# Attention values taken less the class token's value, with the class key left only in the denominators

## The diff under test

The values are projected from `ztv`, which is `zt` less the class row's normalized input, so each is the value less the class value. As the weights of a softmax sum to one, the class value is added once, through `bout`. The third term of each weighing goes. The class key's exponentials are spread over partitions by a product with a table (`spread_pc`, once an image), turned by VectorE (`turn_pc`) and added to each group's denominator in `normal`. Group 0's normalization moves from step 8i+10 to 8i+12, behind `join_max`. The spread takes a place in the order of the two banks, ahead of the logits. The residual's first two uses of `bout` on GpSimd move into step 6. The class token's own weighing loses its third term too.

```diff
@@ plan and m_uses
-        plan("normal0", 10, 67)
+        plan("normal0", 12, 67)
...
+            if s == 3:
+                uses += [("pc", i - 1)]
             uses += [("lg", due("lg", k))]
@@ ScalarE
             def copy_zt(j):
                 m, full, free, n = m_of("zt", j)
                 act.wait_ge(full, n + 1)
-                act.activation(zt[:, :, :], m[:, :].rearrange("p (k t) -> p k t", k=KC), ACT.Copy).then_inc(free, 1)
+                act.activation(zt[:, :, :], m[:, :].rearrange("p (k t) -> p k t", k=KC), ACT.Copy).then_inc(zt_ready, 1)
+                act.wait_ge(ztc_ready, 2)
+                for kk in range(KC):
+                    last = act.activation(ztv[:, kk, :], m[:, kk * NP_:(kk + 1) * NP_], ACT.Identity, bias=nzc[:, kk:kk + 1])
+                last.then_inc(free, 1)
@@ VectorE
+            def turn_pc(i):
+                m, full, free, n = m_of("pc", i)
+                dve.wait_ge(full, n + 1)
+                dve.transpose(pct[:, :], m[:, 0:NP_]).then_inc(free, 1)
...
                 dve.wait_ge(o_turned, n)
-                step.done(dve.reciprocal(rec[:, :], ot_b[:, :, HD]))
+                if gr == 0:
+                    taken(dve, "pc", i)
+                step.done(dve.tensor_tensor(out=den[:, :], in0=ot_b[:, :, HD], in1=pct_b[:, :, gr], op=ALU.add))
+                step.done(dve.reciprocal(rec[:, :], den[:, :]))
...
             for k in range(LAST):
                 if k == 5:
...
+                    dve.tensor_tensor(out=bout[:, :], in0=bank[2][:, 0:D], in1=bout[:, :], op=ALU.add).then_inc(setup_dve, 1)
...
-                if due("normal0", k) is not None:
-                    normal(due("normal0", k), 0)
...
+                if s == 3 and has(i - 1):
+                    turn_pc(i - 1)
+                if due("normal0", k) is not None and k == 67:
+                    normal(B - 1, 0)
                 if k < 72 and due("lg", k) is not None:
                     copy_lgt(due("lg", k))
                 if s == 4:
                     if has(i):
                         join_max(i, 0)
+                    if due("normal0", k) is not None:
+                        normal(due("normal0", k), 0)
                     if has(i + 2):
                         stats_g(i + 2)
@@ TensorE
             def weigh(i, gr):
-                pe.wait_ge(pck_ready, 2 * i + c + 1)
...
-                for t in range(3):
+                for t in range(2):
                     for r in range(4):
                         head, rows = 8 * c + 2 * r + ab, slice(32 * r, 32 * r + 32)
-                        if t < 2:
-                            lhs, rhs = vv[:, i, t, head, :], pt[:, (2 * gr + r // 2) % 4, r % 2, t, :]
-                        else:
-                            lhs, rhs = vblk[:, head, :], pck[:, i % 2, c, :]
-                        last = mm(o[rows, 0:NP_], lhs, rhs, t == 0, t == 2)
+                        last = mm(o[rows, 0:NP_], vv[:, i, t, head, :], pt[:, (2 * gr + r // 2) % 4, r % 2, t, :], t == 0, t == 1)
                 last.then_inc(pv_done, 1)
+
+            def spread_pc(i):
+
+                m, full = use_bank("pc", i)
+                pe.wait_ge(pck_ready, 2 * i + 2)
+                for r in range(4):
+                    last = mm(m[32 * r:32 * r + 32, 0:NP_], tab[:, T_PS + 32 * r:T_PS + 32 * r + 32], pck[:, i % 2, :], True, True)
+                last.then_inc(full, 1)
...
             def project_v(j):
                 m, full = use_bank("v", j)
+                taken(pe, "zt", j)
                 for t in range(2):
                     for kk in range(KC):
-                        last = mm(m[:, t * D:(t + 1) * D], zt[:, kk, t * P:(t + 1) * P], wqkv_t[:, kk, 2 * D:3 * D], kk == 0, kk == KC - 1)
+                        last = mm(m[:, t * D:(t + 1) * D], ztv[:, kk, t * P:(t + 1) * P], wqkv_t[:, kk, 2 * D:3 * D], kk == 0, kk == KC - 1)
...
                 if k == 4:
                     pe.wait_ge(setup_dve, 6)
+                    for c in range(KC):
+                        mm(bank[2][:, 0:D], vct[:, c, :], wo_t[:, c, :], c == 0, c == KC - 1)
...
                     out_project(due("op", k))
...
+                if s == 3 and has(i - 1):
+                    spread_pc(i - 1)
                 if due("lg", k) is not None:
                     logits(due("lg", k))
```

More of the change, by code:

```diff
@@ L45 @@
 T_QM = T_KM + 32
-T_HM = T_QM + 32
-T_SEL = T_HM + HEADS
+T_PS = T_QM + 32
+T_SEL = T_PS + 4 * 32
 T_BM = T_SEL + 4
@@ L88, in shape_tables @@
             for m in range(4):
-                tab[32 * c + 4 * n + m, T_HM + 8 * c + 2 * m + n] = 1
+                tab[32 * c + 4 * n + m, T_PS + 32 * m + 2 * c + n] = 1
     tab[p, T_SEL + r] = 1
@@ L198, in vit_block @@
         rec = lo.add("rec", [P, NP_ // 32])
+        den = lo.add("den", [P, NP_ // 32])
+        pct = lo.add("pct", [P, NP_])
         xin = at("xin", [P, C, PATCH, GRID, PATCH], F32, x_at)
@@ L205, in vit_block @@
         zt = hi.add("zt", [P, KC, NP_])
+        ztv = hi.add("ztv", [P, KC, NP_])
         z = hi.add("z", [P, 2, D])
@@ L220, in vit_block @@
         mrow = hi.add("mrow", [CR, 2, NP_])
-        pck = hi.add("pck", [P, 2, 2, NP_])
-        vblk = hi.add("vblk", [P, HEADS, 32])
-        vcr = hi.add("vcr", [P, D])
+        pck = hi.add("pck", [P, 2, NP_])
+        vct = hi.add("vct", [P, KC, P])
+        nzc = hi.add("nzc", [P, KC])
         cqk = hi.add("cqk", [P, 4])
@@ L233, in vit_block @@
         ptc = hi.add("ptc", [P, 2, B, 32])
-        ptk = hi.add("ptk", [P, B, 32])
         om = hi.add("om", [P, 2, D])
@@ L321, in vit_block @@
         cls_proj, cls_set = sem("cls_proj"), sem("cls_set")
+        zt_ready = sem("zt_ready")
         m_full = [sem("m_full0"), sem("m_full1")]
@@ L349, in vit_block @@
         gid_ready = sem("gid_ready")
-        CLEARS = 11
-        CLS_SETS = 6
+        CLEARS = 8
+        CLS_SETS = 4
         TAB_DMAS = 3
@@ L540, in _ @@
                     e = MID[(k - 8 * (B - 2) - 4) // 4]
-                    sp.wait_ge(setup_dve, 7)
+                    sp.wait_ge(setup_dve, 8)
                     sp.wait_ge(u_stats, B)
@@ L601, in token_norm, with scale_h @@
                 pool.tensor_tensor(out=nb, in0=nb, in1=s2, op=ALU.mult).then_inc(tok_norm, 1)
-            def residual(j):
+            def scale_h(j):
                 for t in range(2):
@@ L607, in residual @@
                     step.done(last)
+            def residual(j):
                 pool.tensor_tensor(out=h[:, j % 4, :, :], in0=h[:, j % 4, :, :],
@@ L646, in _ @@
             pool.wait_ge(late_in, 16 * LATE_DMAS)
-            residual(0)
-            pool.tensor_tensor(out=hcb[:, :], in0=hc[0:B, :], in1=bout[0:B, :], op=ALU.add).then_inc(h_ready, 1)
-            residual(1)
+            scale_h(0)
+            scale_h(1)
             for k in range(LAST):
@@ L661, in _ @@
                     post(due("post", k))
+                if k == 6:
+                    pool.wait_ge(setup_dve, 8)
+                    residual(0)
+                    pool.tensor_tensor(out=hcb[:, :], in0=hc[0:B, :], in1=bout[0:B, :], op=ALU.add).then_inc(h_ready, 1)
+                    residual(1)
                 if s == 7 and has(i + 2):
+                    scale_h(i + 2)
                     residual(i + 2)
@@ L784, in exp_cls @@
                 act.wait_ge(d_ready, 2 * i + c + 1)
-                rows = pck[32 * c:32 * c + 8, i % 2, c, :]
+                rows = pck[32 * c:32 * c + 8, i % 2, :]
                 act.activation(rows, rows, ACT.Exp, scale=1.0 / HD ** 0.5).then_inc(pck_ready, 1)
@@ L860, in _ @@
                     act.wait_ge(full, n + 1)
-                    act.activation(ptc[:, :, :, 0:HEADS], m[:, 0:2 * P].rearrange("p (t b h) -> p t b h", t=2, b=B), ACT.Copy)
-                    act.activation(ptk[0:1, :, 0:HEADS], m[0:1, 2 * P:3 * P].rearrange("p (b h) -> p b h", b=B),
-                                   ACT.Copy).then_inc(free, 1)
+                    act.activation(ptc[:, :, :, 0:HEADS], m[:, 0:2 * P].rearrange("p (t b h) -> p t b h", t=2, b=B), ACT.Copy).then_inc(free, 1)
                 if k == AT_OCC:
@@ L931, in _ @@
             for n in range(2):
-                dve.memset(pck[:, n, :, :], 0.0).then_inc(cleared, 1)
-            dve.memset(vblk[:, :, :], 0.0).then_inc(cleared, 1)
-            dve.memset(vcr[:, :], 0.0).then_inc(cleared, 1)
+                dve.memset(pck[:, n, :], 0.0).then_inc(cleared, 1)
             dve.memset(q128[:, :, :, :], 0.0).then_inc(cleared, 1)
             dve.memset(ptc[:, :, :, :], 0.0).then_inc(cleared, 1)
-            dve.memset(ptk[:, :, :], 0.0).then_inc(cleared, 1)
             dve.memset(lgt[:, :, :], 0.0).then_inc(cleared, 1)
@@ L1015, in cls_diff @@
                 rows = slice(32 * c, 32 * c + 8)
-                dve.tensor_tensor(out=pck[rows, i % 2, c, :], in0=scls[rows, i % 2, :], in1=mrow[rows, i % 2, :],
+                dve.tensor_tensor(out=pck[rows, i % 2, :], in0=scls[rows, i % 2, :], in1=mrow[rows, i % 2, :],
```

(34 more changed lines are left out.)

## The computation

```python
h = concatenate([broadcast(cls_tok), layernorm(patches @ W)], axis=1)    # 8 x 257 x 256
z = layernorm(h)
q, k, v = split(z @ w_qkv.T, 3)                                          # 16 heads of 16
q, k = rotary(q), rotary(k)
attn = softmax(q @ k.T / sqrt(16))                                       # over 257 keys
h = h + (attn @ v) @ w_out.T + b_out
```

## The kernel as it stood

| | |
|---|---|
| median of 3 runs | 627.58 us (625.75 to 628.49) |
| the profiled execution | 623.19 us, span 621.4 us |
| TensorE busy (matmul) | 553.5 us, 89% |
| VectorE busy | 302.2 us, 49% |
| ScalarE busy | 229.2 us, 37% |
| GpSimd busy | 262.0 us, 42% |

### Its profile

One profiled execution on the slowest core, in us unless ns is written; L12 is line 12 of the kernel. 1 busy time (PEld: TensorE's weight loads), 2 busy tenths in 40 slices (PEclk: granted clock), 3 DMA queues, 4 the chain that ended last, 5 costly groups with the idle time before them and its releaser, 6 DMA issues.

```text
span 621.4 us, 12922 instructions
## 1 busy us (share of the span) xinstructions
PE 553.5 (89%) x4609; PEld 453.9 (73%) x4610; DVE 302.2 (49%) x658; ACT 229.2 (37%) x384; POOL 262.0 (42%) x365
## 2 busy tenths in 40 slices
PE   2977999999999998875169999999999999999993
PEld 2765656676666655543159999999999999999992
DVE  7467487878778877476872222222222222222210
ACT  2522474666566656543012222222222222222220
POOL 4377362644554530133033444444444444444422
PEclk9998899999999999896579999999999999999997
DMA  8500000000100024349711222222222222222221
GB/s 222 192 2 2 3 2 3 3 20 21 35 20 20 21 88 141 124 157 413 262 32 28 35 35 41 34 42 34 34 34 37 39 34 40 36 34 34 35 24 18
DMA packets 27090, 37.71 MB, mean 61 GB/s; under 512 B 2712, under 2 KB 22960, under 8 KB 27056
## 3 DMA queue, kind: packets, MB, share of 16 engines
q1 hardware_dynamic: 17136, 24.04, 11.6%
q0 software_dynamic: 7680, 10.49, 10.7%
q10 hardware_dynamic: 2240, 2.70, 1.4%
HBM read 27.38 MB, written 9.58 MB: 59 GB/s over the span
## 4 chain that ended last, share of the span: by engine, by line
PE 77%; DVE 12%; issue 4%; POOL 2%; ACT 2%; DMA 1%; SPq 1%; POOLq 0%; ACTq 0%; DVEq 0%
PE m_ps L1384 23%; PE s_ps L1384 21%; PE o_ps L1384 16%; PE st_ps L1384 12%; DVE mx L1000 3%; PE o_ps L1730 1%; DMA xin<-x 1%; DVE h L1040 1%; DVE ot L1026 1%; SPq L465 1%; PE s_ps L1411 1%; PE m_ps L1492 1%; DVE oc L1033 1%; ACT xt L725 1%; DVE oq L1030 1%
## 5 line engine op out<-in xcount | busy, mean ns | idle before, releaser
L687 POOL DMA_INDIRECT out<-yb,s_idx x40 | 75.6, 1890 | 101.8 <-DVE yb L1346 100.4
L1000 DVE TENSOR_REDUCE mx<-s_ps 128x4 f32<-128x1024 f32 x64 | 77.9, 1217 | 50.4 <-PE s_ps L1384 50.3
L1384 PE MATMUL s_ps<-kr,qm 32*128 32x256 f32 x512 | 74.3, 408 | 9.9 <-DVE mx L1000 9.8
L780 ACT ACTIVATE pt<-st_ps 128x1024 f32<-128x1024 f32 x60 | 61.4, 1023 | 57.5 <-PE st_ps L1384 57.5
L1384 PEld LDWEIGHTS st_ps<-xgt,w1c 128*128 128x128 f32 x640 | 74.5, 192 | 2.4 <-ACT xgt L908 1.4
L1384 PEld LDWEIGHTS s_ps<-xgt,w1c 128*128 128x128 f32 x640 | 74.5, 192 | 2.2 <-ACT xgt L908 1.2
L1384 PE MATMUL st_ps<-xgt,w1c 128*128 128x128 f32 x640 | 74.8, 275 | 1.2 <-ACT xgt L908 1.2
L1384 PE MATMUL s_ps<-xgt,w1c 128*128 128x128 f32 x640 | 74.8, 275 | 1.0 <-ACT xgt L908 1.0
L1384 PE MATMUL o_ps<-w_sb,ht 128*128 x320 | 72.4, 379 | 0.0
L1384 PE MATMUL m_ps<-w_sb,ht 128*128 x320 | 72.4, 379 | 0.0
L1384 PE MATMUL st_ps<-qm,km 32*128 32x256 f32 x480 | 68.5, 402 | 0.0
(11 more groups left out here) (272 smaller groups left out, 794.9 us busy)
## 6 DMA issues: line engine op xcount, KB each, us to landing
w_sb<-w SPq DMA_DIRECT2D x16, 1024.0 KB, 8.2
out<-h SPq DMA_DIRECT2D x6, 256.0 KB, 2.1
xn_rows<-xn SPq DMA_DIRECT2D x6, 256.0 KB, 4.5
xin<-x SPq DMA_DIRECT2D x8, 128.0 KB, 4.5
xin<-x ACTq DMA_DIRECT2D x8, 128.0 KB, 5.4
wq_raw<-w_qkv SPq DMA_DIRECT2D x1, 768.0 KB, 7.2
xg<-xn_rows,g_idx POOLq DMA_INDIRECT x40, 2.8
out<-yb,s_idx POOLq DMA_INDIRECT x40, 4.1
```

The source lines that it names most:

```text
L687: pool.indirect_dma_start(out[:, :], bass.IndirectOffsetOnAxis(s_idx[:, par, :], 0), yb[:, par, :], None, compute_op=ALU.add).then_inc(y_a ...
L780: act.activation(pt[:, n % 4, :, :, :].rearrange("p r t q -> p (r t q)"), st_of(n)[:, :], ACT.Exp, scale=1.0 / HD ** 0.5).then_inc(exp_don ...
L1000: dve.tensor_reduce(out=mx[:, i % 2, :, col0:col0 + 2], in_=s_ps[:, :].rearrange("p (r t k) -> p t r k", r=2, t=2), op=ALU.max, axis=AX.X) ...
L1384: return pe.matmul(out_, lhs, rhs, start=start, stop=stop)
```

## Timing with the edit

The kernel now needs 2.0% more time.

The changed kernel took 638.77 us (median of four runs, 637.58 to 639.11) against 626.66 us for the kernel before: a ratio of 1.0196, 95% interval 1.0168 to 1.0223, so 12 us slower. The profiled execution took 638.81 us, span 637.0 us. Medians here take in every run, ratios and intervals leave out runs in a slower state, so that an experiment's ratio can differ a little from the ratio of its medians.

What follows compares the result with a forecast made beforehand. It took TensorE to bound attention, with scores waiting for VectorE's fixed-order maximum. Five late images at 1.5 us slower, two early at 0.4, tail and setup nothing to 1 each: 7 to 9, less overlap 6.5, so 634 us (625 to 641).

Steps and rivals of the forecast that it cites:

- The logits wait 1.1 to 1.2 us, in five images, 6 us.: Attention, TensorE: logits wait for the bank freed by VectorE's rotation of the keys, 1.1 to 1.2 us, five images, 6 us.
- The normalization of group 0 in front of the sixth maximum costs 0.65 us, and the added sum 0.24 in the next step.: VectorE's order: moved normalization overruns 0.64 us idle time, delaying the next scores some 0.65 us; the following step grows 0.24.
- The bank of the turned input is held longer, 0.3 us.: zt bank: held for two more ScalarE passes, of which the query projection waits for an estimated 0.3 us.
- A weighing gives back 0.45 us, but not the one ahead of the seventh scores.: TensorE: each shortened weighing saves 0.45 us, lost where scores wait for the sixth maximum; two count per late image, 0.9.
- the spread's own product: TensorE: the one spread per image gives back 0.5 us of the saving, 4 us in all.
- A late image is 1.5 us slower.: Each late image: gains 0.9 us, pays 1.2 + 0.65 + 0.25 + 0.3 = 2.4, net 1.5 slower, five times.
- The early ones pay 0.4.: The two early images: each about 0.4 us slower.
- The sum, 7 to 9 us, less what overlaps: 6.5.: Whole kernel: late images, early images, tail and setup make it 7 to 9 us slower, 6.5 after overlap.
- the rest: Tail and setup, with the class products that go subtracted: about nothing to 1 us each.
- If VectorE's waits were absorbed, 10 us would come through and the time be 618.: Strongest opposite case: slack absorbs VectorE's waits, only TensorE's work counts, about 618 us; faster by over 0.5% got 0.18.

## Afterwards

### Why the direction and the range were right, and the size half of what came

The kernel became 12 us slower (ratio 1.0196, interval 1.0168 to 1.0223). The prediction had 634 us, 6.5 us slower, with a range of 625 to 641.

**The main cause is that the spread of the class key's exponentials takes a place between the keys' projection and the logits in the order of two PSUM banks, so TensorE waits for VectorE to rotate the keys before it can make the logits.** Two runs show it from both sides. With that one wait added to the kernel before, and nothing else, the kernel took 636.64 us against 627.09 (ratio 1.0184, 1.0128 to 1.024). With the spread in a part of PSUM of its own and all else of the change kept, it took 628.01 against 625.79 (ratio 1.0028, 1.0007 to 1.0049). In medians the change is made up so: the third term left out and nothing added, 3.2 us faster (622.59 against 625.79); all that was added, but for the spread's place in the bank order, 5.4 us slower (628.01); that place, 10.8 us slower (638.77).

Point by point, with the images counted from 0:

- *The logits wait 1.1 to 1.2 us, in five images, 6 us.* The wait was right: in a late image the time from the start of VectorE's fourth row maximum to the start of its fifth grew from 3.50 to 4.66 us, and TensorE idled 1.10 us. Four images have it, not five. **The step that failed is the price of this wait.** It was set at its own length, five times 1.2, and it is worth 10 to 11 us. In the run with the wait alone the granted clock fell to 0.5 after TensorE had idled and run its short logits, and what followed ran at 1.2 in place of 2.4 GHz: image 6, at full clock, lost 1.24 us, and images 3 to 5, each with a stretch at half clock, 2.8 us. The Trainium skill says, under TensorE: Matmul & The Clock Gate, What's actually happening, that the slow clock is the default and that activity lifts it. The trace agrees as far as the order goes: in this run each of the three falls stands behind the idle time. The changed kernel's profiled run is less plain. Of its four waits one has a fall behind it (image 5: 4.81 us from the fifth maximum to the sixth where image 4 took 3.66, at a clock of 0.82 and 0.50 in the windows). A second stretch, in image 1, stands behind waits of 1.08 and 1.86 us for VectorE's maximum; the kernel with the spread in its own part of PSUM has these too (1.18 and 1.85 us) and no fall. So what the falls cost the changed kernel is inferred, as the 10 to 11 us less the 4.7 us that the waits last. The clocks bear it out: the mean granted clock was 0.941 over its four runs and 0.950 over the ten with the spread's own place, which over 637 us is an estimated 5 us. That an idle microsecond can bring the clock down is shown by the run with the wait alone; why one wait does and the next does not is open.
- *The normalization of group 0 in front of the sixth maximum costs 0.65 us, and the added sum 0.24 in the next step.* Measured 0.54 and 0.16 in a late image. With the normalization moved alone in the kernel before, 0.33 of it came in a late image, and 632.6 us against 625.79 in the whole, a median between two runs near 628 and two near 637. Moved one step earlier instead, in the kernel with the spread's own place, it stood ahead of the copy of the logits, the output projection waited 1.77 us or more for that bank in four images, and the kernel took 644.9 us.
- *The bank of the turned input is held longer, 0.3 us.* Right: in the changed kernel the query projection's weights wait 0.29 us for ScalarE's second copy. From an image's first maximum to its third it takes 8.21 us against 8.36 before; without the third term alone it is 7.92, so 0.29 us is given back there.
- *A weighing gives back 0.45 us, but not the one ahead of the seventh scores.* Right: with the third term left out and nothing added, a late image took 26.54 us instead of 27.85, three times 0.43, and the two distances around that weighing stayed at 3.12 and 3.44. The sum for a late image had only two weighings' gain, 0.9 us, and left out the spread's own product, which it had priced at 0.5 us. The third weighing gives 0.43 us, and from the third maximum to the fifth the kernel with the spread's own place takes 6.89 us where the one without the third term takes 6.46, 0.43 us as well, so these two cancelled by luck.
- *A late image is 1.5 us slower.* 1.29 us where the clock held (27.85 to 29.14), in two of the five images it counts; image 5, partly at half clock, paid 2.5 us, image 6, which has nothing to gain at its start, 2.0. *The early ones pay 0.4.* Images 1 and 2 paid 1.0 and 0.6 us in the kernel with its own bank for the spread, and image 1 of the changed kernel 2.5, part of it at half clock.
- *The sum, 7 to 9 us, less what overlaps: 6.5.* Five times 1.5, twice 0.4 and 0 to 1 for the rest are 8.3 to 9.3, and no row stood behind the overlap that was taken off. With measured sizes and no price for the clock the sum is 2.2 + 4.7 = 6.9 us (the change with the spread's own place, and the four waits), close to 6.5. The rest of the 12 us, some 5, is put down to the clock, which the sum did not have; that the result still fell into the range is owed to the range's width.
- *If VectorE's waits were absorbed, 10 us would come through and the time be 618.* Even the removed work alone, with nothing in its place, brought 3.2 us (622.59 against 625.79).

What is left open: the runs differ in clock in the first image, ahead of any changed work of the weighings, by up to 7 us of that image (25.23 us in the kernel before and 32.03 in the one without the third term, in the profiled runs), and no run isolated why.

### What to carry to other kernels

When a use is put into a fixed rotation of two buffers, list for each neighbour behind it whose release it now waits for; here the cheap product took 0.6 us an image and its neighbour's new wait, in four images, cost the kernel 10 us. A late reader does the same: with the normalization ahead of the copy of the logits, the output projection waited 7.2 us in four images for that copy. Then ask what an idle microsecond on TensorE costs at the clock that follows it, not only how long it lasts. And before work is taken off the busiest engine, check by the releasers which of its steps wait for another engine's fixed order, for there the saving is nothing: of four equal savings an image, three counted, and of the 7 us that they sum to in the profiled run 3.2 arrived in the median.

### What the runs showed of the hardware

With the logits' wait alone in the kernel before, 1.10 us of idle TensorE and 1.06 us of short matmuls were followed by a fall of the granted clock from 1 to 0.5 in three images of four; it cost each 1.6 us beyond the wait. In the changed kernel's profiled run the same wait was followed by a fall in one image of four. A kernel whose TensorE is 99% busy over a hundred microseconds is thus less tolerant of a short gap than its busy share suggests. The mean granted clock was 0.946 to 0.957 in the runs of the kernel before, 0.939 to 0.942 in those of the changed kernel, 0.934 to 0.947 with the wait alone. It is no measure of speed between kernels: without the third term it was 0.938 to 0.948, and that kernel was the fastest (622.59 us).

A VectorE operation on 8 elements a partition took up to six times its length beside GpSimd. In the changed kernel `den<-ot,pct` took 0.17 us as a rule, but not here, where it ended with GpSimd's addition:

```profile
157.91 1.01 DVE L1049 TENSOR_TENSOR den<-ot,pct 128x8 f32<-128x8 f32 x1
```

```profile
157.62 1.27 POOL L616 TENSOR_TENSOR h<-h,bout 128x512 f32<-128x512 f32 x1
```

GpSimd's ended at 158.89, VectorE's at 158.92. The Trainium skill (SBUF — State Buffer, SBUF: two separate sides) calls the port pair that the two engines share an exclusive lock, held for a whole instruction, also against a VectorE operation with two SBUF inputs; the trace agrees. The reciprocal, with one input, stayed at 0.20 us in each image's attention of the changed kernel.
